# A recurrent scan with a binarised MLP: a first scan on 128 tokens, evictions in thirds, and another last subtile

## The edit

Block 0 of Bx is computed in two halves of 128 tokens: the first before the loop, the second in the loop at step B0_STEP, after the second tile's layer norm, which moves into the loop too. The second tile's load is issued behind the eight slices of W_B, the last slice's cast is split between VectorE and ScalarE, and the split of b_C on VectorE stands between the casts. The evictions of Bx take columns 0 to 86, 86 to 171 and 171 to 256 instead of two halves, six per pair of chunks instead of four; in the second half of the loop they start 14 steps after their matmuls' step instead of 16. VectorE's waits for q, x and the store of y ahead of the output's combination stand on TensorE ahead of the W_C product. The last subtile uses three banks of 512, 256 and 256 columns with a store each, and 12 matmuls on zeros are issued ahead of it, once step T - 14 is reached. The diff, cut:

```diff
@@ -51,7 +51,7 @@
     if b > NB // 2:
 
         return 256 * (b - 1) + 64 * v - 4
-    return (90 if b == 1 else 256 * (b - 1) + 52) + 42 * v
+    return 104 + 36 * v if b == 1 else 256 * (b - 1) + 52 + 42 * v
 
 
 
@@ -86,12 +86,12 @@
 
 
 BXE_STEP = {}
-for _j, _t in enumerate(place(ACT_FREE, 6, 8, 5)):
-    BXE_STEP[0, _j] = _t
+
+B3 = (0, 86, 171, 256)
 for _b in range(1, 5):
     for _v in range(4):
-        for _p, _t in enumerate(place(ACT_FREE, bx_step(_b, _v) + 16, 4)):
-            BXE_STEP[_b, 4 * _v + _p] = _t
+        for _p, _t in enumerate(place(ACT_FREE, bx_step(_b, _v) + (14 if _b > NB // 2 else 16), 6)):
+            BXE_STEP[_b, 6 * _v + _p] = _t
 SIGN_STEP = {}
 for _n in range(16 * HC):
     SIGN_STEP[_n] = place(ACT_FREE, PS + CP * (_n // 16) + CP * (_n % 16) // 16, 1)[0]
@@ -99,7 +99,7 @@
 
 
 LN_TILES = [("s", _k) for _k in range(4)]
-LN_BASE = [None, None, 0, 46]
+LN_BASE = [None, 0, 26, 54]
 for _m in range(2 * NJ):
     if _m % 2 == 1:
         LN_TILES.append(("m", _m // 2))
@@ -125,8 +125,13 @@
 
 
 NPREP = 17
-for _n in range(2, NPREP):
+for _n in range(1, NPREP):
     place_ln(_n)
+
+B0_STEP = LN_STEP[1, 26] + 2
+for _j in range(8):
+    BXE_STEP[0, _j] = place(ACT_FREE, max(B0_STEP + 11 + 9 * (_j // 4), BXE_STEP[0, _j - 1] if _j else 0), 1)[0]
+assert BXE_STEP[0, 7] < bx_step(1, 0) and BXE_STEP[0, 7] < 127
 ABS_STEP = {}
 for _c in range(HC):
     _s = max(SIGN_STEP[16 * _c + 15] + 2, ABS_STEP[8 * _c - 1] + 1 if _c else 0)
@@ -377,12 +382,18 @@
         f1_ps = [pk[1 + p].ap()[:, 0:256] for p in range(2)]
         acc = [pk[3 + s].ap() for s in range(2)]
         al1_ps = pk[1].ap()[:, 0:HC]
-        bx0_ps = [pk[1 + ec // 2].ap()[:, 256 * (ec % 2):256 * (ec % 2 + 1)] for ec in range(DC)]
+
+        bx0_bk = [[pk[1].ap(), pk[2].ap()], [pk[2].ap(), pk[5].ap()]]
+        bx0_ps = [[bx0_bk[s][ec // 4][:, 128 * (ec % 4):128 * (ec % 4 + 1)] for ec in range(DC)] for s in range(2)]
         bx_ps = [pk[5].ap()[:, 256 * p:256 * (p + 1)] for p in range(2)]
 
         tr_q = pk[6].bitcast(BF16).ap()
         wc_ps = pk[5].ap()
-        fin_ps = [pk[5].ap(), pk[1].ap()]
+
+        FIN = ((0, 512), (512, 768), (768, 1024))
+        fin_ps = [pk[5].ap(), pk[1].ap()[:, 0:256], pk[2].ap()[:, 0:256]]
+        warm_ps = pk[3].ap()
+
 
         def sm(name):
             return E(nc.semaphore(name))
...
@@ -423,17 +434,16 @@
             sync.dma_start(out=mk_sb, in_=mk_d).then_inc(s_c[1], 16)
             for r in range(3):
                 sync.dma_start(out=bB_sb[r:r + 1, :], in_=bB_d).then_inc(s_c[2 + r], 16)
-            for k in range(2):
-                sync.dma_start(out=xq[k], in_=xp[128 * k:128 * (k + 1), :]).then_inc(s_xq[k], 16)
+            sync.dma_start(out=xq[0], in_=xp[0:128, :]).then_inc(s_xq[0], 16)
             for r in range(3):
                 sync.dma_start(out=bC_sb[r:r + 1, :], in_=bC_d).then_inc(s_c[5 + r], 16)
             for dc in range(DC):
                 sync.dma_start(out=wbf[dc], in_=wbt[128 * dc:128 * (dc + 1), :]).then_inc(s_wb[dc], 16)
-            for k in range(2, 4):
-                sync.wait_ge(s_nq, 8 * (k - 1))
-                sync.dma_start(out=xq[k % 2], in_=xp[128 * k:128 * (k + 1), :]).then_inc(s_xq[k % 2], 16)
+            sync.dma_start(out=xq[1], in_=xp[128:256, :]).then_inc(s_xq[1], 16)
+            sync.wait_ge(s_nq, 8)
+            sync.dma_start(out=xq[0], in_=xp[256:384, :]).then_inc(s_xq[0], 16)
             for c in range(4):
-                sync.wait_ge(s_wcvD, c + 1)
+                sync.wait_ge(s_wcvD, c + 1 if c < 3 else 5)
                 sync.wait_ge(s_wcvA, c + 1)
                 sync.dma_start(out=raw[c], in_=w12[c, :, :]).then_inc(s_raw[c], 16)
             sync.dma_start(out=b1_sb, in_=b1_d).then_inc(s_c[8], 16)
@@ -520,11 +530,11 @@
             j = NJ - 1
             sync.wait_ge(s_qst[1], 16 * NPS)
             sync.dma_start(out=qi[1][:, 512:1024], in_=q_d[128 * j:128 * (j + 1), 512:1024]).then_inc(s_qi[3], 16)
-            for f in range(2):
-                sync.wait_ge(s_o, 8 * j + 2 * (f + 1))
-                sync.dma_start(out=y_out[128 * j:128 * (j + 1), 512 * f:512 * (f + 1)],
-                               in_=yo[j % 2][:, 512 * f:512 * (f + 1)]).then_inc(s_y[f], 16)
-            sync.wait_ge(s_y[0], 16 * (NJ // 2 + 1))
+            for n, (c0, c1) in enumerate(FIN):
+                sync.wait_ge(s_o, 8 * j + c1 // 256)
+                sync.dma_start(out=y_out[128 * j:128 * (j + 1), c0:c1],
+                               in_=yo[j % 2][:, c0:c1]).then_inc(s_y[n % 2], 16)
+            sync.wait_ge(s_y[0], 16 * (NJ // 2 + 2))
             sync.wait_ge(s_y[1], 16 * (NJ // 2))
 
 
...
@@ -630,12 +640,7 @@
             def comb(j, f, p, what, w=128):
                 c0 = 512 * f + w * p
                 if what == "r":
-                    if p == 0:
-                        vector.wait_ge(s_qi[2 * (j % 2) + f], 16 * (j // 2 + 1))
-                    if p == 0 and f == 0:
-                        vector.wait_ge(s_xo[j % 2], 16 * (j // 2 + 1))
-                        if j >= 2:
-                            vector.wait_ge(s_y[j % 2], 16 * (j // 2))
+
                     i = vector.scalar_tensor_tensor(
                         out=wc_ps[:, w * p:w * (p + 1)], in0=wc_ps[:, w * p:w * (p + 1)], scalar=0.5,
                         in1=qi[j % 2][:, c0:c0 + w], op0=ALU.mult, op1=ALU.mult)
@@ -702,24 +707,28 @@
                     vector.wait_ge(s_bB, 1)
                 vector.scalar_tensor_tensor(out=bB_sb[0:3, :], in0=bB_hi[0:3, :], scalar=mrow[r][0:3, :],
                                             in1=bB_sb[0:3, :], op0=ALU.mult, op1=ALU.add).then_inc(s_bB, 1)
-            for n in range(2):
-                for i_ in range(27):
-                    ln(n, i_)
+            for i_ in range(27):
+                ln(0, i_)
             for dc in range(0, DC, 2):
                 i = vector.tensor_copy(out=wb_sb[:, D * dc:D * (dc + 1)], in_=wbf[dc])
                 i._wait_ge(s_wb[dc], 16)
                 i.then_inc(s_wcvD, 1)
-            for r in range(3):
-                vector.wait_ge(s_c[5 + r], 16)
-            for r in range(2):
-                if r == 1:
-                    vector.wait_ge(s_bC, 1)
-                vector.scalar_tensor_tensor(out=bC_sb[0:3, :], in0=bC_hi[0:3, :], scalar=mrow[r][0:3, :],
-                                            in1=bC_sb[0:3, :], op0=ALU.mult, op1=ALU.add).then_inc(s_bC, 1)
+                if dc == 4:
+                    for r in range(3):
+                        vector.wait_ge(s_c[5 + r], 16)
+                    for r in range(2):
+                        if r == 1:
+                            vector.wait_ge(s_bC, 1)
+                        vector.scalar_tensor_tensor(out=bC_sb[0:3, :], in0=bC_hi[0:3, :], scalar=mrow[r][0:3, :],
+                                                    in1=bC_sb[0:3, :], op0=ALU.mult, op1=ALU.add).then_inc(s_bC, 1)
+
+            i = vector.tensor_copy(out=wb_sb[:, D * 7:D * 7 + 512], in_=wbf[7][:, 0:512])
+            i._wait_ge(s_wb[7], 16)
+            i.then_inc(s_wcvD, 1)
             for ec in range(4, 8):
-                i = vector.tensor_copy(out=d1r[:, 0:128, ec, 1], in_=bx0_ps[ec][:, 0:128])
+                i = vector.tensor_copy(out=d1r[:, 0:128, ec, 1], in_=bx0_ps[0][ec])
                 if ec == 4:
-                    i._wait_ge(s_bxm, DC)
+                    i._wait_ge(s_bx0, 2)
                 i.then_inc(s_bxd, 1)
             vector.wait_ge(s_bxd, 4)
             vector.wait_ge(s_pre, 7)
@@ -825,27 +834,22 @@
             j = NJ - 1
             for w, t0, cnt, bk, p, _ in REST:
                 take_h(w, t0, cnt, bk, p)
-            for f in range(2):
-                for p in range(2):
+            for n, (c0, c1) in enumerate(FIN):
+                m = (c1 - c0) // 256
+                for p in range(m):
+                    cs = slice(c0 + 256 * p, c0 + 256 * (p + 1))
+                    i = vector.scalar_tensor_tensor(
+                        out=fin_ps[n][:, 256 * p:256 * (p + 1)], in0=fin_ps[n][:, 256 * p:256 * (p + 1)], scalar=0.5,
+                        in1=qi[j % 2][:, cs], op0=ALU.mult, op1=ALU.mult)
                     if p == 0:
-                        vector.wait_ge(s_qi[2 * (j % 2) + f], 16 * (j // 2 + 1))
-                        if f == 0:
-                            vector.wait_ge(s_xo[j % 2], 16 * (j // 2 + 1))
-                            vector.wait_ge(s_y[j % 2], 16 * (j // 2))
-                    cs = slice(256 * p, 256 * (p + 1))
-                    i = vector.scalar_tensor_tensor(
-                        out=fin_ps[f][:, cs], in0=fin_ps[f][:, cs], scalar=0.5,
-                        in1=qi[j % 2][:, 512 * f + 256 * p:512 * f + 256 * (p + 1)],
-                        op0=ALU.mult, op1=ALU.mult)
-                    if p == 0:
-                        i._wait_ge(s_wcm, 2 * j + f + 1)
+
+                        i._wait_ge(s_wcm, 2 * j + n + 1)
                     i.then_inc(s_r, 1)
```

(126 more changed lines are left out.)

## What the kernel has to compute

```python
xn = _layernorm(x, axis=-1)
Bx = jnp.einsum('bld,ed->ble', xn, W_B) + b_B
def step(h, bx_t):
    h = jnp.tanh(A * h + bx_t)
    return (h, h)
_, hs = jax.lax.scan(step, h0, jnp.swapaxes(Bx, 0, 1))
s = jnp.einsum('lbd,ed->lbe', hs, W_C) + b_C
g = _silu(_L0_ffn_ref(xn, w1, b1, w2, b2))
return x + s * g
```

## Where the time went without the edit

| what | value |
|---|---|
| time, median of 3 runs | 3395.51 us (3394.34 to 3395.8) |
| the profiled execution: its time, its span on the slowest core | 3394.37 us, 3392.8 us |
| spans of the 8 cores | 3387.0 to 3392.8 us |
| mean granted TensorE clock, by core | 0.758 to 0.764 |
| busy share of PE, PEld, DVE, ACT, POOL | 61%, 33%, 86%, 68%, 2% |
| chain that ended last, by engine | DVE 70%, ACT 25%, issue 3%, PE 1% |
| scan L748, tanh L877 | 16126 each, 173 ns and 159 ns |
| eviction of Bx, L903 (128 x 128) | 496, 381 ns; ScalarE idle before it 1.8 us in all |
| Gelu L919 (128 x 128, from PSUM to bf16) | 512, 273 ns |
| DMA rate over the first 45 us | mean 258 GB/s |

### Its profile

How to read it: one execution, slowest core, us unless ns; L and a number is a source line. 1 busy time by engine, 2 the same in 40 slices (tenths; PEclk the granted TensorE clock), 3 DMA queues, 4 the chain that set the end, 5 groups by cost and what they waited for, 6 DMA issues and landing times.

```text
span 3392.8 us, 68008 instructions; the slowest of 8 cores (3387.0 to 3392.8 us)
## 1 busy us (share of the span) xinstructions
PE 2073.9 (61%) x10180; PEld 1130.3 (33%) x10180; DVE 2902.0 (86%) x21618; ACT 2317.4 (68%) x18705; POOL 54.7 (2%) x147
## 2 busy tenths in 40 slices
PE   4666654566665666655666666666666666666531
PEld 2444432333333333333333333333333333333210
DVE  7888888999899989998888888888888888888876
ACT  6888866666666666666666666666666666666654
POOL 0000000000000000000000000000000000000000
PEclk7667666777777887777777788878778788878765
DMA  5455423544444555454445555555554545445321
GB/s 171 159 159 168 141 85 85 140 138 143 132 131 131 141 132 139 131 141 127 125 131 153 134 156 134 147 144 140 151 147 134 157 140 144 147 127 150 109 76 35
DMA packets 282261, 455.93 MB, mean 134 GB/s; under 512 B 31702, under 2 KB 162774, under 8 KB 277724
## 3 DMA queue, kind: packets, MB, share of 16 engines
q1 hardware_dynamic: 280668, 449.49, 46.5%
q0 software_dynamic: 1152, 2.10, 0.4%
HBM read 394.83 MB, written 58.72 MB: 134 GB/s over the span
## 4 chain that ended last, share of the span: by engine, by line
DVE 70%; ACT 25%; issue 3%; PE 1%; DMA 0%; SPq 0%; POOL 0%; DVEq 0%; ACTq 0%
DVE pk L748 42%; ACT pk L877 17%; DVE pk L768 5%; DVE pk L779 5%; DVE xnq L584 3%; ACT d L903 3%; DVE stq L572 3%; DVE pk L639 1%; ACT stage L887 1%; ACT h_odd L919 1%; DVE pk L659 1%; DVE zb L665 1%; DVE qb L672 1%; DVE raw L646 1%; DVE hsT L624 1%
## 5 line engine op out<-in xcount | busy, mean ns | idle before, releaser
L877 ACT ACTIVATE pk<-pk 128x4 f32<-128x4 f32 x16126 | 1858.9, 159 | 1027.4 <-DVE pk L748 1026.0
L748 DVE TENSOR_TENSOR_SCAN pk<-pk,d 128x8 f32<-128x8 f32 x16126 | 2052.6, 173 | 460.8 <-ACT pk L877 402.2
L1031 PE MATMUL pk<-xfT,w1r 128*128 128x256 bf16 x4096 | 701.4, 329 | 978.3 <-ACT h_odd L919 469.5
L1031 PEld LDWEIGHTS pk<-xfT,w1r 128*128 128x128 bf16 x4096 | 437.8, 114 | 1280.5 <-issue 1163.1
L1002 PE MATMUL pk<-xsT,wb_sb 128*128 128x256 bf16 x1984 | 330.6, 323 | 0.0
L1049 PE MATMUL pk<-w2r,h_odd 128*128 128x512 bf16 x1024 | 300.9, 430 | 10.5 <-DMA w2r<-s_d 10.3
L768 DVE TENSOR_TENSOR pk<-pk,al 128x128 f32<-128x128 f32 x1024 | 288.8, 282 | 0.0
L779 DVE TENSOR_TENSOR pk<-pk,b_sb 128x128 f32<-128x128 f32 x1024 | 288.8, 282 | 0.0
L1002 PEld LDWEIGHTS pk<-xsT,wb_sb 128*128 128x128 bf16 x1984 | 203.4, 113 | 85.4 <-issue 23.9
L903 ACT ACTIVATE d<-pk 128x128 f32<-128x128 f32 x496 | 188.7, 381 | 1.8 <-PE pk L1002 1.8
L584 DVE TENSOR_SCALAR xnq<-xq,mvq,rsq 128x128 bf16<-128x128 f32 x512 | 168.9, 332 | 1.9 <-POOL rsq L545 1.9
(11 more groups left out here) (74 smaller groups left out, 1375.9 us busy)
## 6 DMA issues: line engine op xcount, KB each, us to landing
w1r<-s_d SPq DMA_DIRECT2D x512, 256.0 KB, 3.8
w2r<-s_d SPq DMA_DIRECT2D x1024, 128.0 KB, 3.7
raw<-w SPq DMA_DIRECT2D x32, 1024.0 KB, 6.5
xq<-xp SPq DMA_DIRECT2D x32, 512.0 KB, 4.7
s_d<-stage SPq DMA_DIRECT2D x64, 256.0 KB, 5.8
xq<-xm SPq DMA_DIRECT2D x32, 512.0 KB, 4.6
q_d<-qb SPq DMA_DIRECT2D x64, 256.0 KB, 2.4
raw<-xm SPq DMA_DIRECT2D x32, 512.0 KB, 5.9
```

Source lines behind the costliest of these rows:

```text
L748: i = vector.tensor_tensor_scan(out=u_ps[bk][t % 8], data0=h_in, data1=d1s, initial=0.0, op0=ALU.mult, op1=ALU.add)
L877: i = scalar.activation(out=h_out, in_=u_rd[bk][t % 8], func=AF.Tanh)
L1031: i = tensor.matmul(out=f1_ps[g % 2], lhsT=w1r[g % 3][:, 128 * dc:128 * (dc + 1)], rhs=xfT[i_ % 2][:, 256 * dc:256 * (dc + 1)], start=(dc ...
```

## Expected

The prediction took the alternating VectorE scan and ScalarE tanh, 8192 steps, to set the end. It summed 7 us before the first scan, 9.5 in the loop and 1.5 in the tail to 18 us, so 3378 us, range 3371 to 3388 us.

## Measured

The kernel now needs 0.54% less time.

| | before | after |
|---|---|---|
| median of 6 runs | 3395.16 us (3393.81 to 3395.8) | 3376.52 us (3375.04 to 3378.54) |
| ratio, 95% interval | | 0.9946 [0.9933, 0.9959] |
| first scan starts, median of the 8 cores | 32.92 us | 24.72 us |
| first to last scan, median | 3345.46 us | 3336.92 us |
| last scan to the end, median | 10.11 us | 8.22 us |

The change made the kernel 18.6 us faster. The three parts of the span are read from the traces of all cores, and they make up the difference: 8.2 us before the first scan, 8.5 us in the loop, 1.9 us in the tail. The last line counts from the start of the last scan. On core 7, the slowest of both profiled executions, the parts are 6.9, 7.0 and 2.0 us, and its span fell by their sum, 15.8 us.

What follows compares the result with a forecast made beforehand.

Steps and rivals of the forecast that it cites:

- the three places: Only places said able to move the time: what comes before the first scan, what lengthens a step, and the tail.
- The first scan, forecast near 25 us: Before the loop: first scan moves from 32.67 us to near 25 us, 7.5 us gained, counted as 7 in the sum.
- the second tile's load behind the weights: Before the first scan: moving this 512 KB load, at 258 GB/s, brings W_B's last slice about 2 us forward.
- The 0.5 us set aside: In the loop: work moved there from before the first scan may give back 0.5 us.
- The evictions, forecast at 9.5 us: In the loop: thirds of about 0.30 us fit the step's gap; 496 evictions each save about 0.02 us, 9.5 us.
- The waits, said to be worth nothing: In the loop: moving the output's waits off VectorE is worth nothing the prediction can see.
- The tail, forecast at 1.5 us: After the last scan: three banks save 0.4 us, a raised clock 2 us more, counted by half; 1.5 us together.
- The feared loss: Loop's second half: earlier evictions find matmuls unfinished, 60 groups at up to 0.82 us, 49 us, ending near 3427; slower 0.05.

## Looking back

### Why the prediction was right, and where its terms were off

The forecast was 3378 us and the kernel takes 3376.52 us instead of 3395.16 us. The main cause of the gain is in two places of nearly equal worth: the first scan no longer waits for the second tile of 128 tokens (32.92 to 24.72 us, 8.2 us), and the loop's 8192 steps became shorter by 8.5 us in all. In the loop, Bx's evictions in thirds, short enough for the gap that ScalarE has in every step, saved 6.9 us, and waits that left VectorE 2.6 us; steps of over 600 ns took 1.5 us back, and 0.5 us is not accounted for. The tail gave 1.9 us. Each of the three places was rightly found, but that the time came within 1.5 us is in part luck: the evictions were put 2.6 us too high and the waits 2.6 us too low, and the 1.5 us of the long steps, which were put at nothing, stand against 1.2 us that the first scan and 0.4 us that the tail gave beyond their terms.

**The first scan, forecast near 25 us: right.** The argument was that TensorE, not the weights, ended last, because it waited for the second tile and then had 64 matmuls of 256 columns in 8.56 us ahead of it. With the 128-token first scan alone put into the kernel before, it was 9.4 us faster (3397.03 instead of 3406.45 us, on another chip), its first scan at 24.83 us. A term was mis-sized: the second tile's load behind the weights was to bring W_B's last slice 2 us forward, taken from a mean rate of 258 GB/s that includes the start, where little moves. It was 1.4 us (the last cast at 22.07 instead of 23.46 us), and with the load put back ahead of the weights the first scan still came at 26.32 us. The 0.5 us set aside for the second tile's work that moved into the loop was not needed: the loop took 3345.52 us with it and 3345.46 us without.

**The evictions, forecast at 9.5 us: the mechanism right, the size not.** One pair of neighbouring steps, 0.43 us with an eviction and 0.41 us without, was taken for the mean of 496 (and 496 times 0.02 us is 9.9, not 9.5). Over all of them a step with a 128-column eviction took 422.1 ns, about 15 ns above the others, not 20; on the slowest core the middle 80% lay between 407 and 433 ns. With thirds they take 407.8 ns, so 6.9 us came back. With the thirds alone the kernel was 5.6 us faster (3400.85 instead of 3406.45 us), the 6.9 us less what the long steps took back. That ScalarE's total work on evictions rose from 189 to 230 us did not matter, as the forecast implied: an eviction of 309 ns fits into the gap, one of 381 ns does not.

**The waits, said to be worth nothing: wrong.** The prediction saw no worth in moving VectorE's waits ahead of the output's combination to TensorE; the step that failed is that a wait already met costs nothing. The rows it went by held no step with three waits in a row. Three of them in a row on VectorE, between the scan and the combination, were 69 ns apart and pushed the combination 0.12 us back and the next scan with it: 29 steps took 496 instead of 407 ns, 29 x 0.089 = 2.6 us. With these waits alone moved to TensorE, which is busy 61% of the time, the steps fell to 407 ns and the kernel was 3.3 us faster (0.9992 [0.9983, 1.0001]; the time alone would not have settled it, the steps do).

**The tail, forecast at 1.5 us: 1.9 us.** The forecast counted 0.4 us for a shorter last pass (the last subtile's columns in three banks of 512, 256 and 256 instead of two of 512) and half of 2 us for a clock raised by matmuls on zeros, which no row seemed to show. The row it read, sixteen matmuls in 5.93 us or 0.37 us each "at the low clock", did show a rise: the first of these matmuls start up to 0.43 us apart, the last four 0.21 to 0.26 us, and the granted clock over them is 0.60. With the three banks alone the kernel took 3405.27 us against 3406.45 us, 1.2 us less, which its interval does not tell from nothing; from the last scan to the end the traces have 10.11 us before, 9.70 us with the banks alone and 8.22 us after. By that the banks gave about 0.4 us and the zeros 1.5 us, a rough split, since three kernels with the old tail range from 10.39 to 10.99 us on the chip of the banks' run.

The zeros bring the upper clock level earlier; it comes without them too. On the slowest core twelve matmuls on zeros ran back to back for 5.3 us at a granted clock of 0.50, and in the stretch behind them it was 0.92. The Trainium skill (TensorE: Matmul & The Clock Gate, Part 1, What's actually happening) calls the throttled state the default and says that "activity releases the throttle"; the two stretches, 0.50 and 0.92, agree. Without the zeros the last subtile started at 0.50 and the rise came only while its matmuls ran, which then spanned 5.44 instead of 3.79 us (medians of the cores). The zeros have a price that the forecast did not count: on three cores, the slowest among them, they still ran when the last subtile was ready, and its matmuls started 1.25 to 1.60 us behind the last scan, on the other five 0.85 to 0.89 us.

**The feared loss did not come, a smaller one did.** Evictions two steps earlier in the loop's second half were to find their matmuls unfinished in up to 60 places, 49 us. In the trace after, ScalarE waits for TensorE ahead of an eviction in the first half only, where the evictions start as far behind their matmuls as they did; in the second half it waits at none, on any core. But steps of over 600 ns lose 4.7 us instead of 3.2 us. The thirds bring this: with the thirds alone such steps lost 4.6 us, in the kernels without thirds 3.0 to 3.5 us (medians of the cores). About 0.5 us of it is in two steps that take 0.65 and 0.69 us on every core of both kernels with thirds, and 0.41 us without: in them a binarisation of 0.31 us on ScalarE starts 0.24 and 0.28 us behind the scan instead of just before or with it, and the tanh has to wait for it. On the slowest core the longest step takes 3.23 us instead of 1.70, and the wait in it is this, in the timeline after:

```profile
414.90 3.76 PE L1048 MATMUL pk<-raw,onesh 128*128 128x512 f32 x4
...
418.92 1.89 PE L1034 MATMUL pk<-xsT,wb_sb 128*128 128x256 bf16 x8
...
421.06 1.05 PE L1034 MATMUL pk<-xsT,wb_sb 128*128 128x256 bf16 x8
...
422.14 0.31 ACT L910 ACTIVATE d<-pk 128x86 f32<-128x86 f32 x1 [2.78 <-PE pk L1034]
```

and in the timeline before:

```profile
425.21 1.05 PE L1002 MATMUL pk<-xsT,wb_sb 128*128 128x256 bf16 x8
```

Bx's matmuls stood behind the float32 matmuls of the binarisation in TensorE's order, and ScalarE, which carries the tanh as well, waited for them. The step is in the loop's first half, so the earlier start has no part in it. Part of the difference on this core is the clock: eight of Bx's matmuls took 1.89 us after, at a granted clock of 0.50, and 1.05 us before, at 1.00. Over the cores of all the kernels without thirds this step took 1.3 to 2.8 us, with thirds 1.8 to 3.2 us; how much of that is the thirds' is not shown.

### What to carry to other kernels

In a loop of two engines that alternate, look at the length of single steps, sorted by what stands in them, and not at busy shares: a filler is free as long as it fits into the gap and lengthens the step when it does not, so cutting it can pay even where the total work grows. A wait that is long met still costs its place in the instruction stream, here 89 ns a step for three in a row; several in a row belong on the engine that has room. And where one transfer or one result ends a chain, ask how much of what stands ahead of it the first consumer needs.

### What was not expected of the hardware

The same program runs at two paces on different cores. Four kernels, each with one part of this change, ran on one chip. There cores 5 and 7 took 408.3 to 409.0 ns for a step without an eviction, in all four, and the other six cores 406.7 to 407.1 ns. Over 8192 steps that is 12 to 16 us, nearly as much as the whole change gained, and it sets the time, since the slowest core counts. Their first scan and their tail come when those of the others do, and the granted clock of TensorE is the same. The spans by core of the run with the first-scan part alone, the clock behind them:

```profile
core 4: 3380.6 us, clock 0.760
core 5: 3391.9 us, clock 0.756
core 6: 3381.8 us, clock 0.761
core 7: 3395.7 us, clock 0.758
```

In the profiled executions before and after only core 7 stands out, with 407.7 ns (the others 407.1) and 407.4 ns (the others 406.6 to 406.8). The longer step shows in ScalarE's instructions and not in VectorE's: with the first-scan part alone the tanh took 159.7 and 160.1 ns in the mean on cores 5 and 7 and 158.5 to 158.6 ns on the other six, the scan 173.2 and 173.3 ns against 173.0 to 174.0 ns. What makes ScalarE slower on these cores was not found.
